# A mixture-of-experts table with one region per expert, and a reordered tail, in a one-core attention and FFN layer

## Chip, core and metric

One core of a Trainium2 chip. The time is the device time of one launch, in microseconds (us). Every duration below comes from the profile of one execution, or from the timed runs where it says so.

## What is computed

The input x is (4, 1024, 128) in float32, so 4096 tokens. All of it is float32.

```python
x = x + attention(layernorm(x), Wq, Wk, Wv)      # softmax(q k^T) / sqrt(128) @ v, per batch of 1024 tokens
# then, on the new x, with 8 experts, D=128, H=256:
scores = softmax(x @ w_router + b_router)        # x here is layernorm(x)
expert = argmax(scores);  prob = max(scores)     # top 1
h = relu(x @ w1[expert] + b1[expert])
x = x + (h @ w2[expert] + b2[expert]) * prob
```

## The kernel before

The 4096 tokens go through attention in eight groups of 512 (`GROUPS`, four tiles of 128). A step i of the loop runs the logits and the softmax of group i beside the transposes and the value product of group i-1 and the residual, second norm, routing and table writing of group i-2. Each engine has its own program, and the order in it is written out by hand. Semaphores join the programs. An engine runs its instructions in the order written.

**Routing.** For a group r, VectorE's `choose` finds the expert of each token, TensorE's `count` makes ranks and totals, and VectorE's `place_rows` (L604, 20 instructions in two parts) turns them into a row number for each token. Rows of one expert go to 128-row blocks of a DRAM table of 39 blocks (`BLOCKS`). The blocks are handed out as they are needed, so `place_rows` keeps the next free row, the room left and a scan over the experts. GpSimd's `scatter_rows` (L436) writes four tiles of a group with four indirect DMAs. A row has 260 floats: the normed x, the new x, the probability, the token, the expert and one spare. GpSimd fills the whole table with padding at the start (L396, two transfers of 5.07 MB together).

**Block order.** The blocks are worked off in three stages (`STAGES`) of 13, 8 and 18 blocks: those surely full after group 4, those surely full after group 6, and the rest after group 7. `order_blocks` (L691) on VectorE makes the list of a stage. SyncE sends the list to DRAM (L325) and back (L328) to have it in one row, then for each block loads its number into a register (L334) and issues the load into one of 16 buffers `block_in` (L341).

**A block.** Block a has its number along the whole pipeline. TensorE transposes its rows (L1079), ScalarE copies the result (L895), TensorE runs the two "up" matmuls with w1 (L1086), ScalarE adds b1 and takes the relu (L901), TensorE runs the two accumulating "down" matmuls with w2 (L1094) into one PSUM place `ps_down`, VectorE adds b2 (L736), then scales and adds the residual (L739), and GpSimd scatters the rows to the output with one indirect DMA (L456). The w1 of the block's expert is first copied by VectorE to a buffer `block_w1` (L729), of which there are two. The expert is read from the block's own first row (`expert_of`, L281).

The programs hold these calls in this order once the attention is through:

- TensorE, `moe(a)` (L1074): transpose of block a, up of block a-1, down of block a-2.
- VectorE, `moe(a)` (L724): w1 copy of block a, output (L736, L739) of block a-2.
- ScalarE, `moe(a)` (L890): copy of block a, relu of block a-1.

The first blocks are mixed with the last group's attention and routing by hand (VectorE L795 to L827, TensorE L1173 to L1208, GpSimd L478 to L487). There `residual`, `stats2_of`, GpSimd's `scale_x1` (a power, L385), `norm2`, `transpose_xn2`, `router`, `choose`, `count` and `place_rows` of group 7 follow each other, and `order_blocks(1)` comes after them.

Of the kernel before, what the change touches and what calls it, by code (L numbers as in the profile page):

```python
# [25 lines left out]
F32 = mybir.dt.float32  # L26
F32R = mybir.dt.float32r
BF16 = mybir.dt.bfloat16
I32 = mybir.dt.int32
# [6 lines left out]
ROUTE_STEPS = 20  # L36
# [3 lines left out]
def build_layer(nc, x, Wq, Wk, Wv, w_router, b_router, w1, b1, w2, b2, out):  # L40
# [10 lines left out]
    ROW = 2 * D + 4  # L51
    C_PROB, C_TOKEN, C_EXPERT = 2 * D, 2 * D + 1, 2 * D + 2
    NO_TOKEN = 1 << 20
    RING = 16
# [9 lines left out]
    table = nc.dram_tensor("expert_rows", (BLOCKS * P, ROW), F32, kind="Internal").ap()  # L64
    block_order = nc.dram_tensor("block_order", (BLOCKS, 1), I32, kind="Internal").ap()
    table_blocks = table.rearrange("(n p) c -> n p c", p=P)

    with ExitStack() as ctx:
# [33 lines left out]
        steps128 = sb("steps128", [P, T, E])  # L102
# [24 lines left out]
        cap = sb("cap", [P, E])  # L127
        nxt = sb("nxt", [P, E])
        need = sb("need", [P, E])
        over = sb("over", [P, T, E])  # L130
        scan = sb("scan", [P, 4, 2 * E])
        fresh = sb("fresh", [P, E])
        delta = sb("delta", [P, E])
        beyond = sb("beyond", [P, T, E])
        moved = sb("moved", [P, E])
        place = sb("place", [P, T, E])
        place1 = sb("place1", [P, T])
        position = sb("position", [P, 2, T], I32)

        block_number = sb("block_number", [P, BLOCKS])  # L140
        block_end = sb("block_end", [P, BLOCKS])
        slot_number = sb("slot_number", [P, 1])
        numbers = sb("numbers", [P, BLOCKS + 1], I32)
        every = sb("every", [P, BLOCKS])
        open_end = sb("open_end", [P, 2, E])
        allocated = sb("allocated", [P, 2, 1])
        at_end = sb("at_end", [P, BLOCKS, E])
        is_open = sb("is_open", [P, BLOCKS])
        free = sb("free", [P, BLOCKS])
        taken = sb("taken", [P, BLOCKS])  # L150
        taken_now = sb("taken_now", [P, BLOCKS])
        up_to = sb("up_to", [P, BLOCKS])
        turn = sb("turn", [P, BLOCKS])
        matched = sb("matched", [P, BLOCKS])
        order_f = sb("order_f", [P, len(STAGES)])
        order_i = sb("order_i", [P, len(STAGES)], I32)
        order_row = sb("order_row", [1, BLOCKS], I32)
# [3 lines left out]
        block_w1 = [sb(f"block_w1{n}", [P, H + HC])[:, :] for n in range(2)]  # L161
# [66 lines left out]
        order_out = [sem(f"order_out{n}") for n in range(len(STAGES))]  # L228
        order_in = [sem(f"order_in{n}") for n in range(len(STAGES))]
# [37 lines left out]
        POSITION_STEP = 16  # L267
        PICK_STEPS = 6
        CONSTS = 4 + E + T + 1 + 5 + 1 + 5
# [5 lines left out]
        ps_down = ps_s[1][:, G:G + D]  # L275
# [4 lines left out]

        def expert_of(eng, engine, a):  # L281

            loaded(eng, a)
            cell = block_in[a % RING][0:1, C_EXPERT:C_EXPERT + 1].bitcast(I32)
            return nc.values_load_multi_w_load_instructions(
                cell, engines=[engine], min_val=0, max_val=E - 1,
                skip_runtime_bounds_check_because="an index among E experts, or an unused row's 0")[1][0]
# [5 lines left out]
        def _(sp):  # L293
# [28 lines left out]
            for n, (r, count) in enumerate(STAGES):  # L322
                lo, hi = FIRST[n], FIRST[n + 1]
                sp.wait_ge(ordered, n + 1)
                sp.dma_start(block_order[lo:hi, :], order_i[0:count, n:n + 1],  # L325
                             allow_slow_non_contiguous=True).then_inc(order_out[n], 16)
                sp.wait_ge(order_out[n], 16)
                sp.dma_start(order_row[0:1, lo:hi], block_order[lo:hi, :].rearrange("n c -> c n"),  # L328
                             allow_slow_non_contiguous=True).then_inc(order_in[n], 16)
                sp.wait_ge(order_in[n], 16)  # L330
                for parity in range(2):
                    sp.wait_ge(rows_out[parity], 16 + 16 * T * len(range(parity, r + 1, 2)))
                for a in range(lo, hi):
                    which = nc.values_load_multi_w_load_instructions(  # L334
                        order_row[0:1, a:a + 1], engines=[mybir.EngineType.SP], min_val=0, max_val=BLOCKS - 1,
                        skip_runtime_bounds_check_because="the number of one of the table's blocks")[1][0]
# [4 lines left out]
                    sp.dma_start(block_in[a % RING], rows).then_inc(b_in[a % RING], 16)  # L341
            for n in range(RING):
                sp.wait_ge(b_out[n], 16 * len(range(n, BLOCKS, RING)))
# [3 lines left out]
        def _(pool):  # L347
# [8 lines left out]
            last_place = kept_in_register("last_place", BLOCKS * P - 1)  # L356
# [37 lines left out]
            table_columns = table.rearrange("(n p) c -> p n c", p=P)  # L394
            for n, (lo, hi) in enumerate(((0, BLOCKS // 2), (BLOCKS // 2, BLOCKS))):
                pool.dma_start(table_columns[:, lo:hi, :],  # L396
                             pad_rows[:, :].unsqueeze(1).to_broadcast([P, hi - lo, ROW])).then_inc(rows_out[n], 16)
# [10 lines left out]
            for j in range(T):  # L408
                pool.memset(steps128[:, j, :], float(P * j)).then_inc(consts, 1)
            pool.iota(tokens[:, :], pattern=[[P, GROUPS * T]], base=0, channel_multiplier=1).then_inc(consts, 1)  # L410
            for state in (cap, nxt, scan, taken):
                pool.memset(state[:], 0.0).then_inc(consts, 1)
            pool.memset(every[:, :], 1.0).then_inc(consts, 1)
            pool.memset(pay[:, :, :, ROW - 1:ROW], 0.0).then_inc(consts, 1)
            pool.iota(numbers[:, 0:BLOCKS], pattern=[[1, BLOCKS]], base=0, channel_multiplier=0).then_inc(consts, 1)
            pool.iota(numbers[:, BLOCKS:BLOCKS + 1], pattern=[[1, 1]], base=1, channel_multiplier=1).then_inc(consts, 1)
            pool.wait_ge(consts, CONSTS - 3)
            pool.tensor_copy(block_number[:, :], numbers[:, 0:BLOCKS]).then_inc(consts, 1)
            pool.tensor_copy(slot_number[:, :], numbers[:, BLOCKS:BLOCKS + 1]).then_inc(consts, 1)
            pool.wait_ge(consts, CONSTS - 1)  # L420
            pool.tensor_scalar(block_end[:, :], block_number[:, :], float(P), float(P), ALU.mult, ALU.add)\
                .then_inc(consts, 1)
            pool.wait_ge(consts, CONSTS)

            def number_rows(r):

                s = r % 2
                wait(pool, rows_out[s], 16 + (r // 2) * 16 * T)
                apart(pool)
                pool.tensor_copy(pay_i[:, s, :, C_TOKEN], tokens[:, r * T:r * T + T]).then_inc(numbered, 1)  # L430
                pool.wait_ge(pick, PICK_STEPS * r + 5)
                apart(pool)
                pool.tensor_scalar(pay_i[:, s, :, C_EXPERT], best_key[:, :], -1.0, float(E),
                                   ALU.mult, ALU.add).then_inc(numbered, 1)

            def scatter_rows(r):  # L436
# [3 lines left out]
                pool.wait_ge(numbered, 2 * r + 2)  # L440
# [21 lines left out]
            def step(i):  # L462
# [8 lines left out]
                if i == 1:  # L471
                    for n in range(2):
                        pool.wait_ge(rows_out[n], 16)
# [17 lines left out]
        def _(dve):  # L491
# [52 lines left out]
            def residual(r):  # L544
# [4 lines left out]
                wait(dve, rows_out[s], 16 + (r // 2) * 16 * T)  # L549
# [25 lines left out]
            def choose(r):  # L575
# [15 lines left out]
                wait(dve, numbered, 2 * r)  # L591
# [12 lines left out]
            def place_rows(r, part):  # L604

                s = r % 2
                last = [0 if part == 0 else 9]

                def did(ins):
                    ins.then_inc(route, 1)  # L610
                    last[0] += 1

                def after(n):

                    dve.wait_ge(route, ROUTE_STEPS * r + n)

                over_tiles = lambda v: v.unsqueeze(1).to_broadcast([P, T, E])
                total = counts[:, T, :]
                ranks = counts[:, 0:T, :]
                if part == 0:  # L620
                    dve.wait_ge(counts_ready, r + 1)
# [99 lines left out]

            expert_at = {}

            def moe(a):  # L724

                if a < BLOCKS:
                    expert_at[a] = expert_of(dve, mybir.EngineType.DVE, a)
# [505 lines left out]
```

## Time and profile before

| | us |
|---|---|
| median of 3 runs | 254.77 |
| lowest, highest run | 253.88, 255.82 |
| the profiled execution | 254.84 |
| its span in the trace | 253.1 |

The trace covers 253.1 us of the profiled execution; 1.74 us of its time lie outside. TensorE is busy for 90% of the span, VectorE for 69%, ScalarE for 52%, GpSimd for 41%. Times in the trace count from the span's start. PE is TensorE (PEld its weight loads), DVE VectorE, ACT ScalarE, POOL GpSimd, SP SyncE, and SPq the instructions by which SyncE issues DMAs.

### The profile page before, as it was taken

To read this page: it belongs to the slowest core of one execution; us is meant where nothing else is said; L and a number is where in the kernel's file an instruction comes from. 1 tells how busy PE (TensorE), PEld (TensorE's weight loads), DVE (VectorE), ACT (ScalarE), POOL (GpSimd) and SP (SyncE) were. 2 spreads that over 40 slices of the span, in tenths; PEclk is the share of its full clock that TensorE was granted. 3 is DMA by queue.
4 is the path that set the end of the run, shared out by engine and by line. 5 is a ranking of instruction groups with operands and counts; after the bars stand their busy time and mean duration, and the time that the engine had idled before them with its cause. 6 is when DMAs were issued, how large, how long until landed. Compare 5 with 4: busy or idle time off the path is not lost.

```text
span 253.1 us, 4844 instructions
## 1 busy us (share of the span) xinstructions
PE 227.6 (90%) x1318; PEld 172.7 (68%) x1318; DVE 174.4 (69%) x664; ACT 131.9 (52%) x312; POOL 102.6 (41%) x166
## 2 busy tenths in 40 slices
PE   6989999999999999999999989999746589999950
PEld 5867666777677767767777657678545568888840
DVE  3376553968977877986876895857688667666640
ACT  2337577368358358557644454664403156666620
POOL 3870020120640550451340350173327678767670
PEclk9999999999999999999999999999976589999996
DMA  4999980010200120210020125421002273764100
GB/s 122 293 340 372 336 206 21 0 43 17 91 22 0 44 84 0 85 42 4 21 105 4 62 65 167 109 85 34 22 0 76 74 202 97 195 193 136 35 3 0
DMA packets 18838, 24.08 MB, mean 95 GB/s; under 512 B 4617, under 2 KB 14092, under 8 KB 18812
## 3 DMA queue, kind: packets, MB, share of 16 engines
q1 hardware_dynamic: 14747, 12.22, 17.7%
q0 software_dynamic: 4064, 11.56, 13.0%
q8 instruction: 11, 0.18, 0.3%
q14 instruction: 16, 0.12, 0.2%
HBM read 10.12 MB, written 12.01 MB: 87 GB/s over the span
## 4 chain that ended last, share of the span: by engine, by line
PE 77%; DVE 10%; DMA 4%; issue 2%; ACT 2%; SPq 1%; POOLq 0%; POOL 0%; DVEq 0%; ACTq 0%
PE ps_u L1027 21%; PE ps_s L1007 17%; PE ps_t L1016 10%; PE ps_s L1094 8%; PE ps_s L1086 7%; PE ps_m L1055 3%; PE ps_s L1079 2%; PE ps_m L1037 2%; PE ps_m L989 2%; PE ps_m L1049 1%; DMA block_in<-expert_rows 1%; DVE neg_max L527 1%; PE ps_s L997 1%; PE ps_m L982 1%; DMA wv_sb<-in_L_attn_Wv 1%
## 5 line engine op out<-in xcount | busy, mean ns | idle before, releaser
L1027 PE MATMUL ps_u<-probsT,values 128*128 128x512 f32 x128 | 65.8, 600 | 1.6 <-ACT probsT L864 1.6
L1007 PE MATMUL ps_s<-keysT,qT 128*128 128x512 f32 x192 | 54.2, 419 | 1.2 <-DVE keysT L518 0.6
L864 ACT COPY probsT<-ps_t 128x512 f32<-128x512 f32 x56 | 31.9, 588 | 37.5 <-PE ps_t L1016 37.4
L447 POOL DMA_INDIRECT expert_rows<-pay,position x32 | 32.3, 1008 | 42.6 <-DVE scan L662 34.0
L456 POOL DMA_INDIRECT out<-block_out,block_in x39 | 38.5, 988 | 24.9 <-DVE block_out L739 20.9
L856 ACT ACTIVATE probs<-ps_s,neg_max 128x1024 f32<-128x1024 f32 x32 | 35.8, 1118 | 21.8 <-DVE neg_max L527 21.6
L527 DVE TENSOR_REDUCE neg_max<-ps_s 128x1 f32<-128x1024 f32 x32 | 39.1, 1223 | 9.4 <-PE ps_s L1007 8.0
L1007 PEld LDWEIGHTS ps_s<-keysT,qT 128*128 128x128 f32 x192 | 34.9, 188 | 13.2 <-issue 4.4
L1016 PEld LDWEIGHTS ps_t<-ident,probs 128*128 128x128 f32 x256 | 30.6, 141 | 12.1 <-issue 6.3
L1016 PE MATMUL ps_t<-ident,probs 128*128 128x128 f32 x256 | 37.2, 273 | 0.0
L901 ACT ACTIVATE hiddenT<-ps_s,block_w 128x128 f32<-128x128 f32 x78 | 24.4, 364 | 17.1 <-PE ps_s L1086 17.0
L1086 PE MATMUL ps_s<-block_T,block_w 128*128 128x128 f32 x156 | 27.7, 304 | 5.6 <-issue 5.0
L1094 PE MATMUL ps_s<-w_sb,hiddenT 128*128 x156 | 28.2, 307 | 1.0 <-DVE block_y L736 0.7
L1086 PEld LDWEIGHTS ps_s<-block_T,block_w 128*128 128x128 f32 x156 | 22.2, 205 | 8.7 <-issue 7.5
L1094 PEld LDWEIGHTS ps_s<-w_sb,hiddenT 128*128 128x128 f32 x156 | 22.1, 205 | 4.8 <-issue 3.8
L1027 PEld LDWEIGHTS ps_u<-probsT,values 128*128 128x128 f32 x128 | 19.9, 190 | 4.4 <-ACT probsT L864 2.4
L736 DVE TENSOR_TENSOR block_y<-ps_s,b_rep 128x128 f32<-128x128 f32 x39 | 11.3, 290 | 16.1 <-PE ps_s L1094 15.9
L729 DVE COPY block_w<-w_sb 128x258 f32 x39 | 12.2, 313 | 6.3 <-issue 2.9
L895 ACT COPY block_T<-ps_s 128x128 f32<-128x128 f32 x39 | 10.4, 266 | 9.7 <-PE ps_s L1079 9.1
L385 POOL TENSOR_TENSOR rstd<-var,minus_half 128x4 f32<-128x4 f32 x8 | 8.5, 1063 | 17.0 <-DVE var L566 17.0
L739 DVE SCALAR_TENSOR_TENSOR block_out<-block_y,block_in 128x128 f32<-128x128 f32 x39 | 13.8, 353 | 1.4
L371 POOL TENSOR_SCALAR rstd<-mv 128x4 f32<-128x4 f32 x8 | 1.9, 239 | 28.3 <-DVE mv L503 28.0
(131 smaller groups left out, 292.4 us busy)
## 6 DMA issues: line engine op xcount, KB each, us to landing
block_in<-expert_rows SPq DMA_DIRECT2D x39, 130.0 KB, 2.3
expert_rows<-pad_rows POOLq DMA_DIRECT2D x1, 2600.0 KB, 20.2
expert_rows<-pad_rows POOLq DMA_DIRECT2D x1, 2470.0 KB
values<-xn SPq DMA_DIRECT2D x8, 256.0 KB, 2.3
w_sb<-in_L_ffn_w SPq DMA_DIRECT2D x1, 1024.0 KB, 19.5
w_sb<-in_L_ffn_w SPq DMA_DIRECT2D x2, 512.0 KB, 18.2
out<-block_out,block_in POOLq DMA_INDIRECT x39, 2.4
x_all<-in_L_attn_x SPq DMA_DIRECT2D x2, 256.0 KB, 2.9
```

Of the source, the lines that this page charges most:

```text
L447: pool.indirect_dma_start(out=table[:, :], out_offset=bass.IndirectOffsetOnAxis(ap=position[:, s, j:j + 1], axis=0), in_=pay[:, s, j, :], ...
L456: pool.indirect_dma_start(out=out_rows, in_=block_out[a % RING], in_offset=None, out_offset=bass.IndirectOffsetOnAxis(ap=block_in[a % RING ...
L527: dve.tensor_reduce(out=neg_max[:, g % 2, j:j + 1], in_=ps_s[j % 2][:, :], axis=AX.X, op=ALU.max, negate=True).then_inc(max_ready, 1)
L739: dve.scalar_tensor_tensor(block_out[o % RING], block_y[o % 2], rows[:, C_PROB:C_PROB + 1], rows[:, D:2 * D], ALU.mult, ALU.add).then_inc( ...
L856: act.activation(probs_tile(g, j), ps_s[j % 2][:, :], ACT.Exp, bias=neg_max[:, g % 2, j:j + 1], accum_out=row_sum[:, g % 2, j:j + 1]).then ...
L864: act.copy(probsT[:, c % 2, :], ps_t[c % 2][:, :]).then_inc(pT_copied[c % 2], 1)
L901: last = act.activation(hiddenT[h % 2][:, c * P:(c + 1) * P], ps_up(h)[:, c * P:(c + 1) * P], ACT.Relu, bias=block_w1[h % 2][:, H + c:H + ...
L1007: last = pe.matmul(ps_s[j % 2][:, h * G:(h + 1) * G], qT[:, g % 2, qh, j * P:(j + 1) * P], keysT[:, kh, at:at + G], start=(n == 0), stop=( ...
L1016: last = pe.transpose(ps_t[c % 2][:, j * P:(j + 1) * P], probs_tile(p, j)[:, c * P:(c + 1) * P], ident[:, :])
L1027: pe.matmul(ps_u[:, :], values[:, c, :], probsT[:, c % 2, :], start=(c == 0), stop=(c == KC - 1)).then_inc(mixed, 1)
L1086: last = pe.matmul(ps_up(h)[:, c * P:(c + 1) * P], block_w1[h % 2][:, c * P:(c + 1) * P], block_T[h % 2], start=True, stop=True)
L1094: last = pe.matmul(ps_down, hiddenT[d % 2][:, c * P:(c + 1) * P], w2_sb[:, bass.ds(expert_at[d], 1), c, :].rearrange("p a d -> p (a d)"), ...
```

## The change

1. **Table.** Each expert has a region of 33 blocks (`REGION` = 4096 + 128 rows). `place_rows` is five instructions: rank plus the expert's base, times the mask of the chosen expert, sum, cast, base plus total. The expert's number is no longer in the row, which has 258 floats.
2. **Padding.** The table isn't filled at the start. One unused block is padded early. After the last group's `place_rows`, VectorE's `tell_base` gives the end of each region, and SyncE writes one block of padding behind each of the eight (a register load and a DMA each), after the block loads of stage 0 and ahead of those of stage 1. Stage 2's loads wait for these.
3. **Lists from counts.** `order_blocks` works on one partition with tiles of (slots x experts), and leaves block numbers and experts in an SBUF row from which all engines read. The trip to DRAM goes.
4. **w1 buffers.** Four instead of two. VectorE's `moe` is cut into `weights_of` and `output_of`. Blocks 0 to 3 have their copy at the end of the last step, and the others are placed by hand.
5. **Output banks.** From block 6 on, down goes in turn to three PSUM banks.
6. **Tail order.** TensorE, ScalarE, VectorE and GpSimd have their programs after the attention written anew.

The core of the diff:

```diff
-                for parity in range(2):
-                    sp.wait_ge(rows_out[parity], 16 + 16 * T * len(range(parity, r + 1, 2)))
-                for a in range(lo, hi):
+                if r == LAST:
+                    sp.wait_ge(pads_out, 16 * E)
+                    sp.wait_ge(unused_out, 16)
+                for parity in range(2):
+                    sp.wait_ge(rows_out[parity], 16 * T * len(range(parity, r + 1, 2)))
+                for a in range(FIRST[n], FIRST[n + 1]):
...
+                if n == 0:
+                    sp.wait_ge(base_known, 1)
+                    for e in range(E):
+                        at = nc.values_load_multi_w_load_instructions(
+                            base_i[0:1, e:e + 1], engines=[mybir.EngineType.SP], min_val=e * REGION,
...
+                        sp.dma_start(table[bass.ds(at, P), :], pad_rows[:, :]).then_inc(pads_out, 16)
@@ GpSimd's tail
             scale_x1(LAST - 1)
-            scatter_outputs(0, 5)
+            scatter_outputs(0, 3)
             number_rows(LAST - 1)
+            scatter_outputs(3, 4)
+            scatter_rows(LAST - 1)
             scale_x1(LAST)
-            scatter_outputs(5, 6)
-            scatter_rows(LAST - 1)
-            scatter_outputs(6, 7)
             number_rows(LAST)
+            scatter_outputs(4, 7)
             scatter_rows(LAST)
             scatter_outputs(7, BLOCKS)
@@ VectorE
+            def weights_of(a):
+                expert_at[a] = expert_of(dve, mybir.EngineType.DVE, a)
+                wait(dve, b_relu, a - W1_RING + 1)
+                dve.tensor_copy(block_w1[a % W1_RING], ...).then_inc(b_w1, 1)
+            def output_of(o):
+                rows = block_in[o % RING]
                 dve.wait_ge(b_down, o + 1)
-                tt(block_y[o % 2], ps_down, ...
+                tt(block_y[o % 2], ps_down(o), ...
@@ VectorE's tail, its last part
+            place_rows(LAST)
+            output_of(8)
+            weights_of(12)
             order_blocks(1)
-            moe(9)
-            moe(10)
+            tell_base()
+            output_of(9)
+            output_of(10)
             order_blocks(2)
-            for a in range(11, BLOCKS + 2):
-                moe(a)
+            output_of(11)
+            weights_of(13)
+            output_of(12)
+            for a in range(14, BLOCKS):
+                weights_of(a)
+                output_of(a - 1)
+            output_of(BLOCKS - 1)
@@ TensorE
+            def up(h):
+                pe.wait_ge(b_xT, h + 1)
+                pe.wait_ge(b_w1, h + 1)
+                wait(pe, b_relu, h - 1)
...
             def moe(a):
+                rows_in(a)
+                up(a - 1)
+                down(a - 2)
@@ TensorE's tail, its last part
             moe(7)
+            moe(8)
+            moe(9)
             transpose_xn2(LAST)
+            moe(10)
             router(LAST)
-            moe(8)
+            moe(11)
             count(LAST)
-            for a in range(9, BLOCKS + 2):
+            moe(12)
+            up(12)
+            down(11)
+            down(12)
+            rows_in(13)
+            rows_in(14)
+            up(13)
+            for a in range(15, BLOCKS):
                 moe(a)
+            up(BLOCKS - 1)
+            down(BLOCKS - 2)
+            down(BLOCKS - 1)
```

## Rows read from the trace of the kernel before

**Rows 1.** The span in 40 slices: TensorE's busy tenths and its granted clock

```profile
PE   6989999999999999999999989999746589999950
PEclk9999999999999999999999999999976589999996
```

**Rows 2.** Timeline, two blocks of the steady loop: start, duration, engine, line, idle before

```profile
225.81 0.71 PE L1094 MATMUL ps_s<-w_sb,hiddenT 128*128 x4
226.66 0.29 DVE L736 TENSOR_TENSOR block_y<-ps_s,b_rep 128x128 f32<-128x128 f32 x1 [0.30 <-PE ps_s L1094]
226.99 0.35 DVE L739 SCALAR_TENSOR_TENSOR block_out<-block_y,block_in 128x128 f32<-128x128 f32 x1
227.20 0.52 PEld L1094 LDWEIGHTS ps_s<-w_sb,hiddenT 128*128 128x128 f32 x4
227.46 0.30 DVE L729 COPY block_w<-w_sb 128x258 f32 x1
```

**Rows 3.** Timeline of GpSimd: two output scatters in a backlog, and the last

```profile
216.74 0.97 POOL L456 DMA_INDIRECT out<-block_out,block_in  x1 [0.30 <-issue]
218.01 0.97 POOL L456 DMA_INDIRECT out<-block_out,block_in  x1 [0.30 <-issue]
...
245.87 0.97 POOL L456 DMA_INDIRECT out<-block_out,block_in  x1 [0.46 <-DVE block_out L739]
```

**Rows 4.** Timeline: up and down of one block, at either clock level

```profile
174.60 0.53 PEld L1086 LDWEIGHTS ps_s<-block_T,block_w 128*128 128x128 f32 x4
175.16 0.61 PE L1094 MATMUL ps_s<-w_sb,hiddenT 128*128 x4
...
191.55 0.45 DVE L729 COPY block_w<-w_sb 128x258 f32 x1 [0.40 <-ACT hiddenT L901]
192.07 0.93 PEld L1086 LDWEIGHTS ps_s<-block_T,block_w 128*128 128x128 f32 x4 [0.30 <-issue]
193.08 0.98 PE L1094 MATMUL ps_s<-w_sb,hiddenT 128*128 x4
```

**Rows 5.** Windows of TensorE: stretch, length, busy (instructions), granted clock, DMA

```profile
180.30:183.70 3.40, 1.84 (x28) 1.00 0.07 22
183.00:186.00 3.00, 0.00 (x0) 1.00 0.00 0
188.00:192.00 4.00, 4.00 (x31) 0.50 0.06 18
199.00:203.00 4.00, 3.79 (x17) 0.50 0.31 102
206.00:244.00 38.00, 37.00 (x241) 1.00 0.45 125
```

**Rows 6.** Timeline, steps 6 and 7: place_rows, order_blocks(0) and who waits

```profile
139.42 0.15 DVE L624 TENSOR_TENSOR need<-counts,cap 128x8 f32<-128x8 f32 x1
139.49 0.19 DVE L625 TENSOR_TENSOR beyond<-counts,cap 128x32 f32<-128x32 f32 x1
...
143.08 0.48 DVE L695 TENSOR_TENSOR at_end<-block_end,open_end 128x312 f32<-128x312 f32 x1
...
145.88 1.22 DVE L527 TENSOR_REDUCE neg_max<-ps_s 128x1 f32<-128x1024 f32 x1
...
148.87 1.13 PE L1027 MATMUL ps_u<-probsT,values 128*128 128x512 f32 x2 [1.07 <-ACT probsT L864]
```

**Rows 7.** Timeline, the last group's routing

```profile
183.56 1.08 POOL L385 TENSOR_TENSOR rstd<-var,minus_half 128x4 f32<-128x4 f32 x1 [1.15 <-DVE var L566]
...
187.50 1.88 PE L1055 MATMUL ps_m<-wr_sb,xn2T 128*128 128x8 f32 x8 [0.67 <-ACT xn2T L875]
...
192.49 0.16 DVE L624 TENSOR_TENSOR need<-counts,cap 128x8 f32<-128x8 f32 x1
...
195.63 0.47 DVE L695 TENSOR_TENSOR at_end<-block_end,open_end 128x312 f32<-128x312 f32 x1
...
198.34 0.15 DVE L720 CAST order_i<-order_f 128x1 int32<-128x1 f32 x1
...
199.18 0.93 PEld L1086 LDWEIGHTS ps_s<-block_T,block_w 128*128 128x128 f32 x4 [5.25 <-issue]
```

**Rows 8.** Timeline: SyncE's block loads, and TensorE's first block of stage 1

```profile
150.67 10.59 SPq L341 DMA_DIRECT2D block_in<-expert_rows  x13
...
201.87 7.05 SPq L341 DMA_DIRECT2D block_in<-expert_rows  x8
...
205.65 0.33 PE L1079 MATMUL ps_s<-ident,block_in 128*128 128x128 f32 x1 [0.52 <-DMA block_in<-expert_rows]
```

More of the change, by code:

```diff
@@ L126, in build_layer @@
         counts = sb("counts", [P, T + 1, E])
[L127 to L135, printed above, removed]
+        base = sb("base", [P, E])
         place = sb("place", [P, T, E])
         place1 = sb("place1", [P, T])
+        base_i = sb("base_i", [P, E], I32)
@@ L150, in build_layer @@
[L150 to L157, printed above, removed]
+        whole = N * B // P
+        numbers = sb("numbers", [P, E * whole + 2 * E + BLOCKS], I32)
+        full_at = sb("full_at", [P, E, whole])
@@ L266, in build_layer, with ps_down, last_in_same_bank, stage_of @@
         LN2_STEPS = 2 * T + 1
-        POSITION_STEP = 16
+        POSITION_STEP = 4
         PICK_STEPS = 6
-        CONSTS = 4 + E + T + 1 + 5 + 1 + 5
+        CONSTS = 4 + E + 1 + 1 + 3 + 4 + 4
         ps_in = ps_s[0][:, 0:P]
         ps_up = lambda a: (ps_s[0][:, G:G + H], ps_s[1][:, 0:H])[a % 2]
-        ps_down = ps_s[1][:, G:G + D]
+        LATE = 6
+        def ps_down(d):
+            return (ps_s[1][:, G:G + D], ps_t[1][:, 0:D], ps_u[:, 0:D])[d % 3 if d >= LATE else 0]
+        def last_in_same_bank(d):
+            if d <= LATE:
+                return d - 1
+            return d - 3 if d - 3 >= LATE else None
+        def stage_of(a):
+            return sum(a >= FIRST[n] for n in range(1, len(STAGES)))
         def loaded(eng, a):
             eng.wait_ge(b_in[a % RING], 16 * (a // RING + 1))
-        def expert_of(eng, engine, a):
[L283 to L287, printed above, removed]
+        def listed(eng, engine, row, a, top):
+            eng.wait_ge(ordered, stage_of(a) + 1)
+            return nc.values_load_multi_w_load_instructions(
+                order[0:1, row, a:a + 1], engines=[engine], min_val=0, max_val=top,
+                skip_runtime_bounds_check_because="a block of the table or an expert, by the ordering's arithmetic")[1][0]
+        def expert_of(eng, engine, a):
+            return listed(eng, engine, 1, a, E - 1)
         block = ctx.enter_context(nc.Block())
@@ L421, in _ @@
-            pool.tensor_scalar(block_end[:, :], block_number[:, :], float(P), float(P), ALU.mult, ALU.add)\
-                .then_inc(consts, 1)
+            for state in (taken, upto):
+                pool.memset(state[:, :], 0.0).then_inc(consts, 1)
+            pool.memset(one_each[:, :], 1.0).then_inc(consts, 1)
+            at_region, at_block, at_slot = E * whole, E * whole + E, E * whole + 2 * E
+            pool.iota(numbers[:, 0:at_region], pattern=[[REGION, E], [P, whole]], base=P,
+                      channel_multiplier=0).then_inc(consts, 1)
@@ L427, in number_rows @@
                 s = r % 2
-                wait(pool, rows_out[s], 16 + (r // 2) * 16 * T)
-                apart(pool)
+                wait(pool, rows_out[s], (r // 2) * 16 * T)
                 pool.tensor_copy(pay_i[:, s, :, C_TOKEN], tokens[:, r * T:r * T + T]).then_inc(numbered, 1)
[L431 to L434, printed above, removed]
             def scatter_rows(r):
@@ new lines, in place_rows @@
+            def place_rows(r):
+                s, at = r % 2, ROUTE_STEPS * r
+                dve.wait_ge(counts_ready, r + 1)
+                wait(dve, route, at)
+                tt(place[:, :, :], counts[:, 0:T, :], base[:, :].unsqueeze(1).to_broadcast([P, T, E]), ALU.add)\
+                    .then_inc(route, 1)
+                dve.wait_ge(route, at + 1)
+                dve.wait_ge(pick, PICK_STEPS * r + 6)
+                tt(place[:, :, :], place[:, :, :], chosen[:, s, :, :], ALU.mult).then_inc(route, 1)
+                dve.wait_ge(route, at + 2)
+                dve.reduce_sum(place1[:, :], place[:, :, :], axis=AX.X).then_inc(route, 1)
+                dve.wait_ge(route, at + 3)
+                dve.tensor_copy(position[:, s, :], place1[:, :]).then_inc(route, 1)
+                tt(base[:, :], base[:, :], counts[:, T, :], ALU.add).then_inc(route, 1)
@@ L782, in step @@
                     probability(r)
-                    place_rows(r, 0)
+                    place_rows(r)
                 if k is not None:
                     xT_lo_of(k)
-                if r is not None:
-                    place_rows(r, 1)
                 if r == STAGES[0][0]:
-                    note_open_blocks(0)
+                    note_base(r)
                     order_blocks(0)
+                if g == LAST:
+                    dve.wait_ge(experts_in, 16 * (2 + 2 * HC))
+                    for a in range(W1_RING):
+                        weights_of(a)
             for i in range(1, GROUPS):
@@ L949, in _ @@
             evacuate(LAST, 0, 1)
-            moe(0)
+            x_of(0)
             evacuate(LAST, 2)
-            moe(1)
+            x_of(1)
+            relu_of(0)
             evacuate(LAST, 3)
-            moe(2)
+            x_of(2)
+            relu_of(1)
             evacuate(LAST, 4)
-            moe(3)
+            x_of(3)
+            relu_of(2)
+            xn2T_of(LAST - 1)
             evacuate(LAST, 5)
-            moe(4)
-            xn2T_of(LAST - 1)
-            moe(5)
+            x_of(4)
+            relu_of(3)
+            evacuate(LAST, 6)
+            exps_of(LAST - 1)
+            x_of(5)
+            relu_of(4)
+            counts_of(LAST - 1)
             evacuate(LAST, 7)
-            exps_of(LAST - 1)
             mixed_out(LAST)
-            moe(6)
-            counts_of(LAST - 1)
-            moe(7)
+            for a in range(6, 10):
+                x_of(a)
+                relu_of(a - 1)
             xn2T_of(LAST)
+            x_of(10)
+            relu_of(9)
             exps_of(LAST)
-            moe(8)
+            x_of(11)
+            relu_of(10)
             counts_of(LAST)
-            for a in range(9, BLOCKS + 1):
-                moe(a)
+            x_of(12)
+            relu_of(11)
+            relu_of(12)
+            x_of(13)
+            for a in range(14, BLOCKS):
+                x_of(a)
+                relu_of(a - 1)
+            relu_of(BLOCKS - 1)
         @block.tensor
@@ new lines, in rows_in @@
+            def rows_in(a):
+                loaded(pe, a)
+                wait(pe, b_xT, a)
+                pe.transpose(ps_in, block_in[a % RING][:, 0:D], ident[:, :]).then_inc(b_x_psum, 1)
+                expert_at[a] = expert_of(pe, mybir.EngineType.PE, a)
+            def up(h):
+                pe.wait_ge(b_xT, h + 1)
+                pe.wait_ge(b_w1, h + 1)
+                wait(pe, b_relu, h - 1)
+                for c in range(HC):
+                    last = pe.matmul(ps_up(h)[:, c * P:(c + 1) * P], block_w1[h % W1_RING][:, c * P:(c + 1) * P],
+                                     block_T[h % 2], start=True, stop=True)
+                last.then_inc(b_up, 1)
@@ new lines, in down @@
+            def down(d):
+                pe.wait_ge(b_relu, d + 1)
+                if last_in_same_bank(d) is not None:
+                    wait(pe, b_biased, last_in_same_bank(d) + 1)
+                for c in range(HC):
+                    last = pe.matmul(ps_down(d), hiddenT[d % 2][:, c * P:(c + 1) * P],
+                                     w2_sb[:, bass.ds(expert_at[d], 1), c, :].rearrange("p a d -> p (a d)"),
+                                     start=(c == 0), stop=(c == HC - 1))
+                last.then_inc(b_down, 1)
@@ L1175, in _ @@
             transposes(LAST, 1)
-            moe(0)
+            rows_in(0)
             mix(LAST, 0)
@@ L1180, in _ @@
             mix(LAST, 1)
-            moe(1)
+            rows_in(1)
+            up(0)
             transposes(LAST, 3)
@@ L1190, in _ @@
             moe(4)
+            router(LAST - 1)
             transposes(LAST, 6)
             mix(LAST, 5)
-            transpose_xn2(LAST - 1)
             moe(5)
-            router(LAST - 1)
+            count(LAST - 1)
             transposes(LAST, 7)
```

332 lines of the change are left out of this document (128 added, 204 removed).

## The prediction

> **What bounds the kernel now.** I read the slices first, to see the stages. TensorE is full and at full clock until about 180 us, has a hole with a lower clock up to about 205 us, and is full again until 245 us [rows 1]. Then I read the timeline of each stage, and the windows for the clock.
>
> The first stage is attention and TensorE fills it. It has one hole that matters here, in step 7. VectorE runs `place_rows(4)` from 139.42 and `order_blocks(0)` from 143.08, and only then the row maximum of group 7 at 145.88. ScalarE waits for that maximum with its copies queued behind, so TensorE stands for 1.07 us at 148.87 [rows 6].
>
> The hole from 180 to 205 us is the routing of the last group, one thing after another: power at 183.56, router at 187.50, placing at 192.49, list at 195.63 to 198.49, then the trip of the list through DRAM, block loads from 201.87, and block 13 on TensorE at 205.65 [rows 7, 8]. Blocks 9 to 12 could have filled it, but their w1 copies stand behind the list in VectorE's queue: TensorE's weight loads sat idle for 5.25 us before the up at 199.18 [rows 7].
>
> The last stage is 26 blocks. The steady loop has a period of 1.39 us: the down at 225.81 ends at 226.52, VectorE's add of b2 runs from 226.66 to 226.95, and the next down's weights load at 227.20 [rows 2]. That is 0.71 + 0.14 + 0.29 + 0.25 = 1.39, a closed loop through the one `ps_down`. GpSimd in a backlog takes 1.27 us per block [rows 3], so it is close behind. From the last scatter (245.87 + 0.97 = 246.84) to the span's end are 6.3 us, and 1.7 us lie outside the span.
>
> **The change, part by part.**
>
> *Fill at the start, row of 258 floats.* 5.07 MB of writes go. No large wait of TensorE in that stage was for a DMA behind them, and TensorE has its 9 in nearly all slices [rows 1]. I take 0. At most it is the few tenths of idle there, and it can't cost.
>
> *place_rows, order_blocks(0).* In VectorE's steps 20 instructions took 3.1 us (192.49 to 195.63, and the same from 139.42) [rows 6, 7]. Five dependent ones of about 0.2 us take 0.95. The list has about 13 steps on up to 256 elements. By the rate of the 312-element row (0.48 us) and the 8-element one (0.15 us) [rows 6] two take 0.42, five of about 110 elements 0.26, the rest 0.16 to 0.18, which with 0.04 between dependent ones is 3.3 us for stage 0, 3.0 for stage 1 and 3.9 for stage 2, against 2.8, 2.8 and about 1.2 now. With 0.4 to keep `taken` and 0.2 for the base, step 7's maximum comes some 1.4 us earlier, and TensorE's hole there goes: gain 1.1 to 1.5, I take 1.3 us. In the other steps TensorE is the bound and the shorter placing gives nothing.
>
> *GpSimd's new order.* `scale_x1(7)` now stands behind output 3 and the four scatters of group 6. Those start when output 3 is done, about 178.1, and take 5 x 1.27, so the power starts at about 184.2 instead of 183.56: +0.6. The group 7 scatters in turn can start at once when placed.
>
> *Last group's routing.* Placing began at 192.49. The head gives -1.0 (1.3 less the count of group 6, now ahead of group 7's residual), the power +0.6, and `moe(10)` ahead of the router +1.2 at full clock or +2.2 at half. If the blocks 7 to 9 now keep the clock up, router and one block take 1.9 less. So placing starts at 191.4 to 194.3; I take 192.9. Then 0.95 placing, 1.2 for `output_of(8)` and `weights_of(12)` (a 0.30 copy, a 0.29 and a 0.35 with gaps [rows 2]), 3.0 list, 0.5 for `taken` and the bases: 198.5.
>
> *Padding.* SyncE waits for the bases and issues eight DMAs before the stage 1 loads, which are queued behind it. A load with its register costs SyncE 0.86 to 0.96 us (10.26/12 and 6.72/7 between first and last issue [rows 8]); a pad has the same two instructions. 8 x 0.9 = 7.2, with ends 4 (were the issue alone to count, by the 0.33 after the last one's start) and 10. The trip through DRAM, 3.4 us from 198.49 to 201.87, goes. So loads start at 205.8, and with the 3.8 us of before from first issue to TensorE, less some as the number is in SBUF already, block 13 is at TensorE at 209 (207 to 211) against 205.65. Blocks 0 to 12 are through by then, and TensorE has stood for some 10 us.
>
> *Three banks.* The 1.39 loop goes. Next would be GpSimd's 1.27 [rows 3].
>
> *w1 copies, the part that decides.* I wrote out both programs for one block. Before, VectorE's queue is copy(15), output(13), copy(16), output(14). After, the final loop is output(13), copy(15), output(14), copy(16): the copy of a block has moved behind one more output. TensorE's queue is the same in both: transpose(16), up(15), down(14). Output(13) waits for down(13), which stands right ahead of up(15) but for a transpose. So after the change up(15) can't begin until down(13) is drained, put out, and the copy made, and nothing overlaps. The four buffers don't help: it is the order in the queue, not a buffer, that holds the copy. The lead that the early calls build up (copy 4 behind output 0) is given up at blocks 13 and 14.
>
> The loop: 0.14 from the end of down to the add, 0.29, 0.04, 0.35, then 0.12 to the copy, 0.30 [rows 2], 0.07 from the copy's end (192.00) to the weight load (192.07) [rows 4], and from the start of up's weight load to the end of down 1.17 at full clock (174.60 to 175.77) [rows 4]. Sum 2.48 us, against 1.39. The hand-over to TensorE may be 0.25, as behind the add [rows 2]; then 2.66. At half clock up and down take 1.99 (192.07 to 194.06) [rows 4]; with 2.1 for the two and their hand-over the lap is 3.4 us. ScalarE's copy and relu and the transpose lie within the wait.
>
> There are 24 such laps, from the end of down(13) to that of down(37).
>
> **The sum.** Block 13 at 209. Down(13) ends 4.9 later, all at half clock (transpose, copy, two ups of 1.1, a down of 1.0, hand-overs): 213.9. Two laps at 3.4 = 6.8 until the clock is up, 22 at 2.48 = 54.6: 275.3. Down(38) +1.1, output 0.8, GpSimd 0.26 + 0.97: 278.4. The 6.3 behind it: span 284.7. With 1.7 outside: 286.4. The profiled execution of before was 254.84 and the median 254.77, so there is nothing to shift. I predict 286 us, 12% slower. Its own range, with block 13 at 207 and no lap at half clock (280) and with 211 and 2.66 per lap (293), is 279 to 294.
>
> **The clock.** After 4 us without work the clock was at half at 188, though full in the empty window before [rows 5]. In the new loop TensorE works 1.3 of 2.5 us and is never idle for more than about 1.1. The stretch 180.3 to 183.7, with 1.84 of 3.40 us busy, was at full clock [rows 5]; that is the same share, and I take it. But 199 to 203 was at half with 3.79 of 4.00 busy before it rose [rows 5], and the loop at half clock is busy for some 2.4 of 3.4 us; whether that is enough to rise, no row shows. The Trainium skill ("TensorE: Matmul & The Clock Gate", A second HAM failure mode) says that brief idling between groups of matmuls in every iteration can make the clock swing between its levels; by it, with half of the laps at 3.4, the time would be about 296. The row of 180.3 to 183.7 speaks against it, but is a single stretch.
>
> **Rivals.**
> - *The clock stays at half or swings.* For it: 188 to 192 and 199 to 203; against it: 180.3 to 183.7 and the 38 us at 1.00 [rows 5], though those are denser. All laps at 3.4: 213.9 + 81.6 = 295.5, +4.1 + 6.3 + 1.7 = 307.6. A mixture lies between 295 and 308.
> - *Copies do run ahead, and GpSimd becomes the bound* (the other side). It needs the loop above not to close, if VectorE's copy were to get ahead of the output before it. First output at 209 + 4.0, then 25 x 1.27 + 0.97 = 32.7: 245.7, span 252.0, time 253.7, 0.4% below before: it isn't slower. It turns slower once the pads cost more than 1.1 us over my 7.2. Against it: VectorE keeps its order, as the 5.25 us hole shows [rows 7].
> - *The lap is short, the stage 1 start is what costs.* Loop not closed, block 13 at 211 and a cold start: 257 to 259.
>
> **How the numbers follow.** Forecast 0.62, clock low or swinging 0.28, copies ahead 0.06, late start alone 0.04. The range goes from 276 (below the forecast's own, if a hand-over is cheaper than rows say) to 309, and leaves out the last two. A measurement can tell about 1% here. Copies ahead is within 1% at my price of the pads and 3 us better, so faster by over 1%, at their low price of 4: I split its 0.06 into 0.02 faster and 0.04 within. All else is slower: 0.94.
>
> **What would show it.** Right: in the last stage up's weight load follows each w1 copy by about 0.1 us; VectorE's w1 copy follows the residual instruction; starts of neighbouring downs are about 2.5 us apart; GpSimd waits over 1 us for each output. SyncE issues eight pads from about 198.5 and the first block of stage 1 from about 206. The row maximum of group 7 is near 144.5 with no 1 us hole. Wrong: a lap under 1.5 us; or laps of 3.4 at granted clock 0.50; or block 13 on TensorE before 207.

## The result and the profile after

The changed kernel takes 306.12 us (median of 4 runs, 305.98 to 306.16), against 254.32 beside it: a ratio of 1.203, 95% interval 1.197 to 1.208. It lies in the stated range, 20 us above the forecast 286, and close to the 307.6 of the rival in which the clock stays at half. The profiled execution took 305.98 us with a span of 303.9, so 2.1 us lie outside.

The slices of the changed kernel, as [rows 1] of before:

```profile
PE   6899999999999999999999978715656765676560
PEclk9999999999999999999999997855555555555555
```

The last third is the new part: TensorE partly busy, at half clock to the end. By windows (length, busy time and instructions, granted clock, DMA):

```profile
214.00:290.00 76.00, 50.79 (x203) 0.50 0.17 48
```

The timeline of one lap in it, which answers to [rows 2], columns start, duration, engine, line:

```profile
250.12 0.42 PE L1081 MATMUL ps_s<-ident,block_in 128*128 128x128 f32 x1
250.48 0.29 DVE L710 TENSOR_TENSOR block_y<-ps_s,b_rep 128x128 f32<-128x128 f32 x1 [2.29 <-PE ps_s L1100]
...
250.80 0.35 DVE L713 SCALAR_TENSOR_TENSOR block_out<-block_y,block_in 128x128 f32<-128x128 f32 x1
251.27 0.30 DVE L703 COPY block_w<-w_sb 128x258 f32 x1
...
251.64 0.93 PEld L1090 LDWEIGHTS ps_s<-block_T,block_w 128*128 128x128 f32 x4 [1.50 <-ACT block_T L881]
...
252.65 1.06 PE L1100 MATMUL ps_t<-w_sb,hiddenT 128*128 x4
...
253.86 0.29 DVE L710 TENSOR_TENSOR block_y<-ps_t,b_rep 128x128 f32<-128x128 f32 x1 [2.29 <-PE ps_t L1100]
```

Read it as a ring, a round of steps in which each waits for the one before: output (250.48, 250.80), w1 copy (251.27, until 251.57), up's weights 0.07 later, down until 253.71, next output at 253.86. No two of these steps overlap. From output to output are 253.86 - 250.48 = 3.38 us. The row of 251.64 names ScalarE's `block_T` (L881) as what ended the wait. That copy ran from 250.58 to 250.85, 0.8 us earlier; the w1 copy ends right ahead of the weight load. Which of the two holds it had to be tried.

SyncE and the first block of stage 1, as [rows 8]:

```profile
198.90 6.14 SPq L353 DMA_DIRECT2D expert_rows<-pad_rows  x8
205.59 41.75 SPq L345 DMA_DIRECT2D block_in<-expert_rows  x26
```
```profile
208.32 0.47 PE L1081 MATMUL ps_s<-ident,block_in 128*128 128x128 f32 x1 [8.27 <-DMA block_in<-expert_rows]
```

Block 13 is at TensorE at 208.32, after 8 us in which it waited for the load. And step 7, as [rows 6]: the maximum of group 7 now starts at 144.74.

```profile
144.65 0.15 DVE L695 TENSOR_TENSOR taken<-taken,upto 1x8 f32<-1x8 f32 x1
144.74 1.22 DVE L532 TENSOR_REDUCE neg_max<-ps_s 128x1 f32<-128x1024 f32 x1
```

### The profile page after: what moved, and what is told of

Its sections match the earlier page's. It is cut to its first block, busy times and chain, and to the rows that moved or that the text cites. A ratio compares the mean times of both kernels' runs of the same rounds, so it can differ in the third digit from the quotient of the medians.

```text
span 303.9 us, 4732 instructions
## 1 busy us (share of the span) xinstructions
PE 248.3 (82%) x1318; PEld 190.4 (63%) x1318; DVE 161.6 (53%) x560; ACT 132.3 (44%) x313; POOL 98.8 (33%) x154
## 4 chain that ended last, share of the span: by engine, by line
PE 76%; issue 8%; DVE 4%; ACT 3%; SPq 3%; DMA 2%; POOLq 0%; POOL 0%; DVEq 0%
PE ps_u L1030 19%; PE ps_s L1010 15%; PE ps_s L1090 12%; PE ps_t L1019 9%; PE ps_s L1100 4%; PE ps_t L1100 3%; PE ps_u L1100 2%; PE ps_s L1081 2%; PE ps_m L1058 2%; ACT block_T L881 2%; PE ps_m L1040 2%; PE ps_m L992 2%; PE ps_s L1000 1%; PE ps_m L1052 1%; DMA wv_sb<-in_L_attn_Wv 1%
## 5 line engine op out<-in xcount | busy, mean ns | idle before, releaser
L1090 PE MATMUL ps_s<-block_T,block_w 128*128 128x128 f32 x156 | 40.5, 407 | 28.8 <-ACT block_T L881 26.0
L1090 PEld LDWEIGHTS ps_s<-block_T,block_w 128*128 128x128 f32 x156 | 32.3, 289 | 40.0 <-ACT block_T L881 35.5
L851 ACT COPY probsT<-ps_t 128x512 f32<-128x512 f32 x57 | 32.6, 589 | 37.9 <-PE ps_t L1019 37.8
L881 ACT COPY block_T<-ps_s 128x128 f32<-128x128 f32 x39 | 10.4, 266 | 28.7 <-PE ps_s L1081 28.7
L1081 PE MATMUL ps_s<-ident,block_in 128*128 128x128 f32 x39 | 14.8, 380 | 8.8 <-DMA block_in<-expert_rows 8.8
L1100 PE MATMUL ps_s<-w_sb,hiddenT 128*128 x68 | 15.2, 366 | 4.6 <-DVE block_y L710 4.6
L710 DVE TENSOR_TENSOR block_y<-ps_t,b_rep 128x128 f32<-128x128 f32 x11 | 3.2, 291 | 26.3 <-PE ps_t L1100 26.3
L1100 PEld LDWEIGHTS ps_s<-w_sb,hiddenT 128*128 128x128 f32 x68 | 13.4, 274 | 5.2 <-issue 5.2
L710 DVE TENSOR_TENSOR block_y<-ps_s,b_rep 128x128 f32<-128x128 f32 x17 | 4.9, 289 | 20.7 <-PE ps_s L1100 20.4
L1081 PEld LDWEIGHTS ps_s<-ident,block_in 128*128 128x128 f32 x39 | 7.9, 202 | 10.8 <-DMA block_in<-expert_rows 9.4
```

The source lines that it names most:

```text
L851: act.copy(probsT[:, c % 2, :], ps_t[c % 2][:, :]).then_inc(pT_copied[c % 2], 1)
L1081: pe.transpose(ps_in, block_in[a % RING][:, 0:D], ident[:, :]).then_inc(b_x_psum, 1)
L1090: last = pe.matmul(ps_up(h)[:, c * P:(c + 1) * P], block_w1[h % W1_RING][:, c * P:(c + 1) * P], block_T[h % 2], start=True, stop=True)
L1100: last = pe.matmul(ps_down(d), hiddenT[d % 2][:, c * P:(c + 1) * P], w2_sb[:, bass.ds(expert_at[d], 1), c, :].rearrange("p a d -> p (a d)" ...
```

## The experiments

My theory: the place of the w1 copy in VectorE's queue closes the loop, and the sparse loop then holds TensorE's clock at half. Rivals: ScalarE's copy or the moved register load holds up (the row above names ScalarE); the new table, lists and pads (the blocks of padding that SyncE writes) cost the time; the clock doesn't depend on how busy TensorE is. Each time below stands with the kernel before as run beside it.

**1. The copies one output earlier.** The changed kernel with VectorE's last loop reordered:

```diff
             output_of(11)
             weights_of(13)
+            weights_of(14)
             output_of(12)
-            for a in range(14, BLOCKS):
+            for a in range(15, BLOCKS):
                 weights_of(a)
-                output_of(a - 1)
+                output_of(a - 2)
+            output_of(BLOCKS - 2)
             output_of(BLOCKS - 1)
```

> The changed kernel with VectorE's final loop alone reordered: the w1 copy of block a one output earlier (copy 15 ahead of output 13), as before the change. If the place of the copy in VectorE's queue closes the loop, the lap falls from 3.4 us to 1.3 to 1.4 us, block 13 stays at 209 us on TensorE, and the time is about 256 us. If what ends the wait of up is ScalarE's copy of the transposed block, as the table of groups names it, or the register load that now stands between transpose and up, the lap stays over 2.5 us and the time over 285 us.

Measured: 254.83 us against 255.13 (ratio 0.9995, interval 0.994 to 1.005). A second time:

> The kernel with the copies earlier once more, to stand beside the next one on the same chip: 254 to 256 us.

255.69 us (ratio 1.0024, 0.999 to 1.006). All the slowdown is gone with an edit of order alone. ScalarE's copy and TensorE's register load are where they were, so they did not close the loop. The pace is now GpSimd's, as its timeline shows:

```profile
227.49 0.97 POOL L464 DMA_INDIRECT out<-block_out,block_in  x1 [0.30 <-issue]
228.76 0.97 POOL L464 DMA_INDIRECT out<-block_out,block_in  x1 [0.30 <-issue]
230.04 0.97 POOL L464 DMA_INDIRECT out<-block_out,block_in  x1 [0.30 <-issue]
```

**2. The order alone, in the kernel before.** There only VectorE's loop has, from block 15 on, the output ahead of the copy (the edit in words):

```diff
-    copy w1 of block a;  put out block a-2
+    put out block a-2;   copy w1 of block a        # a > 14
```

> The kernel before with one edit: from block 15 on VectorE puts out block a-2 first and copies w1 of block a after it, nothing else of the change. If this order alone makes the slowdown, the lap is 2.5 us at full clock (time 280 to 283) or 3.4 us at half clock (time 300 to 304); TensorE enters this stage at full clock, so this shows too whether a sparse loop keeps the clock or loses it. If the new table, lists and banks are the cause, the time stays at 255 us.

Measured: 300.39 us against 255.13 (ratio 1.178, 1.172 to 1.184). One swap in the old kernel makes 45 of the 51 us, without the new table, lists, pads or banks. Its windows show the clock's part:

```profile
212.00:217.00 5.00, 2.54 (x20) 1.00 0.33 88
218.00:290.00 72.00, 48.26 (x191) 0.50 0.16 43
```

TensorE enters the loop at full clock. For the first late up, at 210.89, its view names VectorE's w1 copy (L729) as what ended a wait of 1.14 us. Its timeline has the first laps at 215.83 - 213.36 = 2.47 us, up to up, the 2.48 that I had worked out, and later ones at 3.39:

```profile
213.36 0.68 PE L1097 MATMUL ps_s<-block_T,block_w 128*128 128x128 f32 x4 [1.23 <-ACT block_T L906]
...
215.83 0.68 PE L1097 MATMUL ps_s<-block_T,block_w 128*128 128x128 f32 x4 [1.23 <-ACT block_T L906]
...
218.29 1.19 PE L1097 MATMUL ps_s<-block_T,block_w 128*128 128x128 f32 x4 [1.23 <-ACT block_T L906]
...
221.68 1.19 PE L1097 MATMUL ps_s<-block_T,block_w 128*128 128x128 f32 x4 [1.13 <-ACT block_T L906]
```

So the loop doesn't only fail to raise the clock; it loses a full one, and keeps it lost.

**3. TensorE kept busy.** The changed kernel, loop as it is, with six idle transposes in each lap:

```diff
             for a in range(15, BLOCKS):
-                moe(a)
+                rows_in(a)
+                keep_warm(6, ps_t[0])
+                up(a - 1)
+                down(a - 2)
```

> The changed kernel with six extra transposes of the identity on TensorE in each lap, between the transpose of block a and up of block a-1, into a PSUM bank that is free by then. The order of the copies is left as the change has it. If the half clock is what stands between 306 and the forecast 286, the granted clock rises to 1.00 in the last stage, the lap is 2.5 us and the time 284 to 288 us. If the clock has nothing to do with how busy TensorE is, it stays at 0.50, the lap is 3.4 us or more and the time 306 to 310 us.

Measured: 285.58 us (ratio 1.119, 1.114 to 1.124). The windows and a lap (the view ends at 243.5, so its last row shows three of the four matmuls):

```profile
209.00:214.00 5.00, 4.48 (x20) 0.50 0.63 157
218.00:268.00 50.00, 38.03 (x301) 1.00 0.22 61
```
```profile
240.66 0.68 PE L1090 MATMUL ps_s<-block_T,block_w 128*128 128x128 f32 x4 [0.59 <-issue]
...
243.12 0.57 PE L1090 MATMUL ps_s<-block_T,block_w 128*128 128x128 f32 x3 [0.57 <-issue]
```

Work that computes nothing takes 20.5 us away from the changed kernel. The lap is 2.46 us, so the order costs its 1.1 us per lap also at full clock. This splits the slowdown: with the reorder at 254.83 and this at 285.58, the ring at full clock is some 31 us, the half clock the other 20.5.

**4. One bank again.** Experiment 1 with the down products of blocks 14 to 38 in one PSUM place, and the waits that go with it:

```diff
-            return (..., ..., ...)[d % 3 if d >= LATE else 0]
+            return (..., ..., ...)[d % 3 if LATE <= d < 14 else 0]
```

> The kernel with the copies earlier, with the down products of blocks 14 to 38 in one PSUM bank again, as before the change. If the one bank closed the 1.39 us loop of before, the spacing of the output scatters goes from 1.28 back to 1.39 us and the time 2.0 to 3.0 us up against the kernel with the copies earlier. If the w1 copies or TensorE's issue set the 1.39, the spacing and the time stay as they are with three banks.

258.28 us (ratio 1.0147, 1.009 to 1.020), against 1.0024 for experiment 1 on the same chip: the intervals don't touch. GpSimd's scatters, waiting for VectorE again, are 1.39 us apart:

```profile
232.04 0.99 POOL L466 DMA_INDIRECT out<-block_out,block_in  x1 [0.41 <-DVE block_out L715]
233.43 0.98 POOL L466 DMA_INDIRECT out<-block_out,block_in  x1 [0.40 <-DVE block_out L715]
```

The three banks are worth 2.6 us at the median, and the loop through `ps_down` is shown.

**5. Pads behind stage 1.** Experiment 1, with SyncE's eight pads after the stage 1 loads:

```diff
-                if n == 0:
+                if n == 1:
                     sp.wait_ge(base_known, 1)
```

> As the kernel with the copies earlier, and SyncE writes the eight pads after the stage 1 loads instead of ahead of them. If the pads held up stage 1 for their 6.7 us, block 13 is on TensorE at 202 to 203 us, and the time is 4 to 7 us below that of the kernel with the copies earlier, near 250 us. If the time is set by GpSimd's backlog or by stage 2's late rows anyway, it is within 1.5 us of it.

253.14 us (ratio 0.9923, 0.987 to 0.997). Again, beside the later ones:

> The kernel with the pads after stage 1 once more, to stand beside the two others on the same chip: 252.5 to 254 us.

253.43 us (median of 12 runs, 250.67 to 255.18; 0.9931, 0.990 to 0.997). Against experiment 1 on its own chip the four runs (252.67 to 254.22) lie below all of the other's (254.51 to 256.39). Block 13 is at TensorE at 199.05, against 206.82 in experiment 1's profile, but the time falls by only 2 us, not 4 to 7. Of these 7.8 us, two go at once: block 13's up waits for its w1 copy until 202.40, against an up at 208.26 before, so 5.9 us are left. Most of the rest is given back where stage 2's loads wait behind the pads: the output scatter of block 13 is 5.9 us earlier than in experiment 1 (206.71 against 212.57), the last one only 1.8 (243.54 against 245.36). This is SyncE's timeline, TensorE at block 21, and GpSimd's hole (its wait) ahead of output 19, whose down stands behind the transpose of block 21:

```profile
203.81 6.04 SPq L353 DMA_DIRECT2D expert_rows<-pad_rows  x8
213.17 16.35 SPq L345 DMA_DIRECT2D block_in<-expert_rows  x18
```
```profile
215.31 0.33 PE L1083 MATMUL ps_s<-ident,block_in 128*128 128x128 f32 x1 [3.12 <-DMA block_in<-expert_rows]
```
```profile
218.62 0.98 POOL L464 DMA_INDIRECT out<-block_out,block_in  x1 [4.27 <-DVE block_out L713]
```

From the last pad's issue (209.85) to the first load of stage 2 are 3.3 us. I read them as the wait for it to land; in the two schedules below in which the last pad goes out four loads earlier, this gap is gone.

**6. Three schedules against this hole.** One pad behind each stage 1 load:

> As the kernel with the pads after stage 1, but SyncE issues one pad behind each of the eight stage 1 loads, so that the pads have landed when the last of these loads is out. If the hole of 4.3 us in GpSimd's output scatters behind block 20 is the wait for the pads to land and for the loads queued behind them, it shrinks by about 3 us and the time is 250 to 251 us against 253. If stage 1 can't bear a load every 1.7 us, the time lost there takes it back and it stays at 253.

253.89 us (0.9966, 0.993 to 1.000): a miss. The last pad still stood behind the last load, so stage 2's first load was no earlier:

```profile
213.64 16.16 SPq L345 DMA_DIRECT2D block_in<-expert_rows  x18
```

The same, with idle transposes while block 13 is awaited:

> As the kernel with the pads between the loads, and TensorE transposes the identity 24 times into a free bank while it waits for block 13. If the half clock of the first stage 1 blocks costs time, the granted clock stays at 1.00 from 198 us on and the time is 0.5 to 1.5 us lower. If GpSimd's scatters and the loads set the pace there, the time stays within 0.5 us.

255.86 us (1.0022, 0.998 to 1.006). A second miss, and 2 us slower than without them, which neither branch had said. The clock was up for block 13's up and down (205 to 210 at 1.00), but was at half again after TensorE's wait for block 21 (220 to 225 at 0.57). Why it is slower stays open: between the last scatters of the two profiled executions are 3.2 us (247.34 and 244.11), of which 1.8 were there already at the end of the opening transposes (9.98 and 8.22). All eight pads between the first and the last four loads:

> As the kernel with the pads after stage 1, but the eight pads stand between the first four and the last four stage 1 loads; the bases are told as late as before. If the wait for the last pad is what costs, it hides behind four loads of 0.85 us: stage 2's loads start near 210.3 us instead of 213.2 and the time is 250 to 251.5 us. Otherwise it stays at 253.

253.65 us (0.9976, 0.994 to 1.001): a third miss. Stage 2's loads follow without a wait from 211.13 on (expected 210.3), but the hole has moved. The load of block 17 stands behind the pads, and down of block 15 behind the transpose of block 17, so GpSimd waits for output 15:

```profile
207.36 19.92 SPq L359 DMA_DIRECT2D block_in<-expert_rows  x22
```
```profile
213.50 0.98 POOL L470 DMA_INDIRECT out<-block_out,block_in  x1 [4.36 <-DVE block_out L719]
```

The number of SyncE's issues between the list and stage 2, eight loads and eight pads, was the same in all three.

**7. Bases told earlier.** That number goes down only if pads are issued before the list is ready (the edit in short):

```diff
+            dve.wait_ge(route, ROUTE_STEPS * GROUPS)
+            dve.tensor_copy(base_i[:, :], base[:, :]).then_inc(base_known, 1)
             order_blocks(1)
             tell_base()                 # its copy to base_i goes
@@ SyncE: 4 pads, 4 loads, 4 pads, 4 loads, stage 2
```

> As the kernel with the pads after stage 1, but VectorE tells the bases ahead of the list of stage 1, and SyncE issues four pads while that list is made, then four loads, four pads, four loads, and then stage 2. If the hole behind block 20 is the wait for the last pad to land, with stage 2's loads behind it, the last pad lands while the last four stage 1 loads are issued, stage 2's loads start near 207 us instead of 213, GpSimd scatters the outputs of blocks 13 to 38 in one run at 1.28 us, and the time is 248 to 250 us: faster than both kernels. If stage 2 is held by something else (group 7's rows, the list), the time stays at 253.

250.00 us against 254.55 (ratio 0.982, interval 0.977 to 0.987), and against 253.43 for experiment 5's kernel on the same chip. It is 1.8% faster than the kernel before, and 18% faster than the kernel as changed. SyncE's timeline:

```profile
195.22 3.19 SPq L341 DMA_DIRECT2D expert_rows<-pad_rows  x4
199.22 2.99 SPq L359 DMA_DIRECT2D block_in<-expert_rows  x4
202.69 2.97 SPq L341 DMA_DIRECT2D expert_rows<-pad_rows  x4
206.22 20.26 SPq L359 DMA_DIRECT2D block_in<-expert_rows  x22
```

The first four of the last row's loads are stage 1's, and stage 2's follow at 210.14 without a wait. That is later than the 207 expected, though this execution's opening transposes took 3.92 us; in experiment 5's second profile, with 4.05, stage 2 began at 214.86. GpSimd waits 1.43 us for output 13 and never longer than 0.99 after it; from output 15 on its scatters are 1.28 to 1.36 us apart.

## Why the prediction was right in its cause and 20 us short

**The loop: right.** The copy of a block behind one more output was named as the part that decides. Experiment 2 makes it in the old kernel, experiment 1 takes it out of the new one. The lap at full clock was worked out as 2.48 and measured as 2.47 (experiment 2) and 2.46 (experiment 3); at half clock 3.4 against 3.39. The cheaper hand-over, 0.07 us, was the one that holds.

**The clock: wrong, and the term of the sum that failed.** I had "two laps at 3.4 = 6.8 until the clock is up, 22 at 2.48 = 54.6". All 24 were at 3.39: down(13) ended at 212.98 and down(37) at 294.36, by these rows, and (294.36 - 212.98) / 24 = 3.39.

```profile
211.82 1.16 PE L1100 MATMUL ps_t<-w_sb,hiddenT 128*128 x4
...
293.30 1.06 PE L1100 MATMUL ps_t<-w_sb,hiddenT 128*128 x4
```

That is 22 x 0.91 = 20.0 us, which with 286.4 gives 306.4 against 305.98. The step behind it was the row of 180.30 to 183.70 [rows 5], one stretch with a busy share like the loop's that showed full clock. It followed on a long stretch at full load, and said nothing on what a loop of that kind does when it goes on. Experiment 2 shows it: at full clock with 2.54 of 5.00 us busy from 212 to 217, at half soon after. The clock had its rival, at 0.28 and 307.6 us, and the range reached to it. The chances were the wrong way about, on a single row. The low end of the forecast's own range was also mis-added: block 13 at 207 and no lap at half clock give 286.4 - 2 - 2 x 0.92 = 282.6, not 280.

The Trainium skill's passage on brief idling in each iteration ("TensorE: Matmul & The Clock Gate", A second HAM failure mode) pointed the right way, and I gave it too little. The trace goes further than it: no swinging here, 0.50 throughout from 214 to 290.

**Block 13 at 209: 208.32.** The padding ahead of stage 1 was worked out as 7.2 us; eight issues took 205.59 - 198.90 = 6.7. From the first load to TensorE were 2.7 us (208.32 - 205.59), where I had some 3.2. Placing started at 193.10 (I had 192.9), from a different sum: the power at 184.41 was as forecast (184.2), but a wait that I had not seen appeared. Down of block 5, in the one bank still used for early blocks, waited for output 4, which now stands behind the residual and the statistics of group 7:

```profile
183.66 0.71 PE L1100 MATMUL ps_s<-w_sb,hiddenT 128*128 x4 [2.89 <-DVE block_y L710]
```

It moved `transpose_xn2` to 187.99, and a router at full clock gave the time back.

**Step 7: right.** The maximum came at 144.74 (144.5 forecast). The last group's transposes start at 159.72 instead of 160.58. Since the changed execution was 0.47 us late at the logits of group 5 (136.91 against 136.44), the step gave 1.3 us, as said.

**The fill: 0, nothing against it.** With the loop undone, the rest of the change comes to no difference (ratios 0.9995 and 1.0024). The fill was not tried by itself. The rows allow a balance: block 13 reached TensorE 2.7 us later than before (208.32 against 205.65, step 7's 1.3 us already in it, and 0.5 of it there since the opening), and the three banks give 2.6 back. Experiment 7, with pads moved out of that path, is 1.8% below the kernel before.

**Copies ahead: the rival was a good one.** It forecast 253.7 us for a loop that doesn't close; experiment 1, which opens it, took 254.8 and 255.7.

## What to carry to other kernels

Before an order written by hand is changed, write the queue of each engine for three iterations side by side and follow one semaphore round: a buffer ring of any depth gives no lead if the refill stands behind an instruction that waits for the last consumer. A loop that becomes sparse on TensorE can pay twice, and the two are told apart by filling the idle time with matmuls that compute nothing. Where a wait for a set of DMAs is moved, count the issues of that queue between the two ends; if their number is the same, the hole only moves.

## What the runs showed that I had not expected

The clock fell in a running loop. In experiment 2 TensorE went from full load (until 209.75) into laps of 2.47 us with no idle stretch above 1.23 us, at 1.00 until 217 and at 0.50 from 218 to 290, with 48.26 of 72.00 us busy by the record. In experiment 3, with 38.03 of 50.00 busy in laps of the same length, it stayed at 1.00. Single stretches of either kind mislead.

The first microseconds differ between executions. The 18 warm-up transposes took 3.84 us in the profiled run of before, 4.05 in that of the changed kernel, and 2.13 in the first profiles of experiments 1 and 5, while the view shows 1.00 for the granted clock in all of them (the rows are of before, the changed kernel and experiment 1):

```profile
6.03 3.84 PE L997 MATMUL ps_s<-ident 128*128 128x128 f32 x18
6.34 4.05 PE L1000 MATMUL ps_s<-ident 128*128 128x128 f32 x18
6.04 2.13 PE L1002 MATMUL ps_s<-ident 128*128 128x128 f32 x18
```

It belongs to the execution and not to the kernel: experiment 5's kernel took 2.13 in one profile and 4.05 in the other, and the second had its first stage 1 load 1.9 us later (198.50 against 196.63). So the 199.05 and 206.82 of experiments 5 and 1 can be set beside each other, but not beside the 208.32 of the changed kernel. How much of the spread between runs (253.16 to 256.44 for before) comes from it isn't shown. A difference of 1 or 2 us between two spans has to be looked for behind this point.

How much work in a lap is needed to hold the clock was not tried, only none and six transposes.
